# Node update of a graph layer, taken tile by tile: raw x is multiplied and its row factor applied after the product, and u is transposed instead of the aggregate

**Profile.** How to read it: one execution, slowest core, us unless ns; L and a number is a source line. 1 busy time by engine, 2 the same in 40 slices (tenths; PEclk the granted TensorE clock), 3 DMA queues, 4 the chain that set the end, 5 groups by cost and what they waited for, 6 DMA issues and landing times.

```text
span 1227.5 us, 18878 instructions
## 1 busy us (share of the span) xinstructions
PE 1132.5 (92%) x5343; PEld 909.3 (74%) x5343; DVE 818.5 (67%) x1640; ACT 852.5 (69%) x1376; POOL 622.9 (51%) x743
## 2 busy tenths in 40 slices
PE   0769999999999999999579999999999999999994
PEld 0658888888888888877334688888888888888872
DVE  3657767677676776566638577777777777777763
ACT  2567678677685776755347778878778878778861
POOL 5330533415244141112101467877778778778777
PEclk9979999999999999999679999999999999999998
DMA  8798423324233241242630645656655656655533
GB/s 229 241 341 298 94 54 72 90 44 92 47 79 79 55 92 25 27 116 39 117 80 1 166 108 142 185 156 177 171 153 140 175 157 175 174 159 141 140 107 93
DMA packets 85821, 154.42 MB, mean 126 GB/s; under 512 B 45505, under 2 KB 48775, under 8 KB 78018
## 3 DMA queue, kind: packets, MB, share of 16 engines
q1 hardware_dynamic: 51214, 122.96, 35.7%
q0 software_dynamic: 34560, 30.90, 12.3%
HBM read 100.68 MB, written 52.97 MB: 125 GB/s over the span
## 4 chain that ended last, share of the span: by engine, by line
PE 86%; DVE 4%; ACT 3%; POOL 3%; issue 2%; DMA 2%; POOLq 0%; SPq 0%; DVEq 0%; ACTq 0%
PE bank L1706 33%; PE bank L1748 18%; PE bank L1988 18%; PE bank L1710 5%; PE bank L1984 3%; PE bank L2040 1%; PE bank L1939 1%; PE bank L1930 1%; POOL rows L694 1%; DMA rows<-in_x_dram,dst_cur 1%; PE bank L1774 1%; PE bank L1835 1%; POOL yb L780 1%; DMA xraw<-in_x_dram 1%; PE bank L1775 1%
## 5 line engine op out<-in xcount | busy, mean ns | idle before, releaser
L704 POOL DMA_INDIRECT message_sums<-zsum,sum_row_i x36 | 73.7, 2046 | 204.0 <-DMA message_sums<-zsum,sum_row_i 152.2
L1748 PE MATMUL bank<-fTh,W1h 128*128 128x500 f32 x360 | 139.7, 388 | 2.4 <-DVE fTl L1188 2.4
L1706 PE MATMUL bank<-W4h,uTh 128*125 128x512 f32 x320 | 132.2, 413 | 0.0
L1988 PE MATMUL bank<-xTh,W3ah 128*128 128x500 f32 x320 | 131.3, 410 | 0.0
L796 POOL TENSOR_TENSOR xnb<-xraw,b_bc 125x512 f32<-125x512 f32 x80 | 103.8, 1297 | 49.8 <-DVE Pex L1550 49.8
L1706 PE MATMUL bank<-W4h,uTl 128*125 128x512 f32 x320 | 126.3, 395 | 0.0
L1706 PE MATMUL bank<-W4l,uTh 128*125 128x512 f32 x320 | 126.2, 394 | 0.0
L1988 PE MATMUL bank<-xTh,W3al 128*128 128x500 f32 x320 | 125.8, 393 | 0.0
L1988 PE MATMUL bank<-xTl,W3ah 128*128 128x500 f32 x320 | 125.2, 391 | 0.0
L1748 PE MATMUL bank<-fTh,W1l 128*128 128x500 f32 x320 | 124.7, 390 | 0.0
L1748 PE MATMUL bank<-fTl,W1h 128*128 128x500 f32 x320 | 124.4, 389 | 0.0
(11 more groups left out here) (291 smaller groups left out, 3195.5 us busy)
## 6 DMA issues: line engine op xcount, KB each, us to landing
message_sums<-b_bc SPq DMA_DIRECT2D x20, 1024.0 KB, 11.1
xraw<-in_x_dram SPq DMA_DIRECT2D x40, 448.0 KB
agg<-message_sums SPq DMA_DIRECT2D x20, 896.0 KB
ob<-in_x_dram SPq DMA_DIRECT2D x20, 896.0 KB
out_dram<-ob SPq DMA_DIRECT2D x20, 896.0 KB
steps_in<-sums_by_time SPq DMA_DIRECT2D x60, 62.5 KB
attr<-in_edge_attr_dram SPq DMA_DIRECT2D x20, 125.0 KB
drow_i<-in_dst_dram SPq DMA_DIRECT2D x10, 244.1 KB
```

The costliest lines, as they stand in the source:

```text
L704: nc.gpsimd.indirect_dma_start(message_sums[:, :], bass.IndirectOffsetOnAxis(ap=(sum_row_last if last else sum_row_i)[:, q:q + 1], axis=0) ...
L1706: op = nc.tensor.matmul(to, l, r, start=(m == 0), stop=(m == len(passes) - 1))
L1748: op = nc.tensor.matmul(banks[m][:, 0:R], l, r, start=(n == 0), stop=(n == len(passes) - 1))
L1988: op = nc.tensor.matmul(banks[m][:, 0:R], l, r, start=False, stop=(n == len(passes) - 1))
```

**Old kernel.**

- median of 3 runs: 1230.02 us (1229.99 to 1231.08)
- the profiled execution's own time: 1229.24 us
- its span in the profile: 1227.5 us
- TensorE busy: 1132.5 us (92%)
- VectorE busy: 818.5 us (67%)
- ScalarE busy: 852.5 us (69%)
- GpSimd busy: 622.9 us (51%)
- mean granted TensorE clock: 0.969 of full speed
- busy from 900 to 1000 us: TensorE, VectorE, ScalarE, GpSimd: 100.0, 72.3, 79.5, 79.3 us
- TensorE busy from 1200 to 1228 us: 11.3 us

**Task.**

```python
xn = layernorm(x)                                   # mean and variance of each row
agg = segment_sum(messages(xn, src, dst, attr), dst)
u = mish(concat([xn, agg]) @ W3 + b3)
y = xn + u @ W4 + b4
x1 = x + layernorm(y) * gamma + beta
out = x1 + ode(layernorm(x1))                       # steps of the sequence, a linear map at the end
```

**Patch.** W3's upper half is centred once, in the edge stage: its mean over the input features is taken from it (four multiplications, one subtraction), and the result goes to HBM and comes back. A row of raw x times that matrix, times the row's 1/deviation, equals the normalised row times W3. So in the node stage raw x is transposed, the product has the rows on the partitions, one tile at a time, and VectorE makes z = product * factor + aggregate in one new operation on each tile. u then has the rows on the partitions and is transposed on TensorE ahead of the second product. ScalarE still normalises x, now only for the sum x + u W4. The transposes of the aggregate are gone. The second product follows two tiles behind the first. Loads of x for the output and the stores go by half groups, the last group's stores by tiles, and the last group's final sum is made on VectorE. The normalisation of the first group ahead of the node stage, and VectorE's refinement of it, are taken out; GpSimd makes the factors.

```diff
+        centred = sums_by_time.rearrange("h n -> (h n)")[0:D * D].rearrange("(p k n) -> p k n", p=128, k=KD)
+        node_pieces = [(centred, W3ah[:, :, :], W3al[:, :, :]), (W4v, W4h[:, :, :], W4l[:, :, :])]
...
-        LOOP = (4, NN - 4)
+        LOOP = (2, NN - 4)
         PRE = S
+        TURNED_FIRST = 2
...
+            sp.wait_ge(s["split_lo"], PIECE_LO[3])
+            sp.dma_start(staging[1], W3av).then_inc(s[STAGED[1]], 16)
...
+            sp.wait_ge(s["centred_made"], 1)
+            sp.dma_start(centred, zsum[:, :, :]).then_inc(s["centred_out"], 16)
...
+            def x_again(j, b, h):
+
+                w, done = slice(2 * h, 2 * h + 2), s[OB_IN[b][h]]
+                sp.dma_start(ob[0:SPLIT, b, w], x_rows[j, 0:SPLIT, w]).then_inc(done, 16)
+                sp.dma_start(ob[SPLIT:P, b, w], x_rows[j, SPLIT:P, w]).then_inc(done, 16)
+
+            def store(j, b, w):
+                sp.dma_start(out_rows[j, SPLIT:P, w], ob[SPLIT:P, b, w]).then_inc(s["stored"], 16)
+                sp.dma_start(out_rows[j, 0:SPLIT, w], ob[0:SPLIT, b, w]).then_inc(s["stored"], 16)
...
+                        else:
+                            sp.wait_ge(s["an_max"], NC)
+                        x_again(i, c, g)
+                    if has(j, 0, -2 * S):
+                        if has(j, 0, -S):
+                            sp.wait_ge(s["o_added"], S * (j - 2) + 2 * h + 2)
+                            store(j - 2, b, slice(2 * h, 2 * h + 2))
+                        else:
+                            for w in (2 * h, 2 * h + 1):
+                                sp.wait_ge(s["yx_done"], S * (j - 2) + w + 1)
+                                store(j - 2, b, w)
+
             run_nodes(sp, nodes)
-            sp.wait_ge(s["stored"], 32 * NN)
+            sp.wait_ge(s["stored"], 32 * (2 * (NN - 1) + S))
 
...
+            def x_norm(c, w, m):
+
+                f = (w + 1) % S
+                if isinstance(m, int) and m < PRE:
+                    act.wait_ge(s["pre_rstd"], 4)
+                else:
+                    act.wait_ge(s["xf_done"], m - PRE + 1)
+                act.wait_ge(s["xt_up"], m + 1)
+                nc.scalar.activation(xraw[:, c, w, :], xraw[:, c, w, :], ACT.Identity, bias=shift[:, f, 0:1],
+                                     scale=rstd[:, f, 0:1]).then_inc(s["xn_done"], 1)
+
...
                 for q in range(S):
                     n, k = S * j + q, q % 2
+                    if has(j, q, -2):
+                        act.wait_ge(s["t_up"], n - 1)
+                        if has(j, q, -4):
+
+                            act.wait_ge(s["y_up"], n - 3)
+                        nc.scalar.activation(uTh[:, k], turned_of(4), ACT.Copy).then_inc(s["ut_hi"], 1)
+                    if has_x(j, q, 1, TURNED_FIRST):
+                        act.wait_ge(s["p_up"], n)
+                        x_high(1 - k, n + 2, 3 - k)
+                    if has(j, q, -4):
+                        m, w, f = n - 4, q, (q + 3) % S
+                        act.wait_ge(s["yf_done"], m + 1)
+                        nc.scalar.activation(yb[:, w, :], yb[:, w, :], ACT.Identity, bias=shift[:, f, 1:2],
+                                             scale=rstd[:, f, 1:2]).then_inc(s["yn_done"], 1)
+                    if isinstance(j, int) and j == 0 and q == 0:
+                        x_norm(0, 0, 0)
+                    if has(j, q, 1):
+                        x_norm(*slot(b, q, 1), n + 1)
+                    if isinstance(j, int) and j == 1 and q == 0:
+                        checked_steps()
                     if has(j, q, 0):
-                        act.wait_ge(s["nz_up"], n + 1)
+                        act.wait_ge(s["z_done"], n + 1)
                         if has(j, q, -2):
 
                             act.wait_ge(s["u_done"], n - 1)
-                        nc.scalar.activation(mish[:, k, :], banks[q][:, 0:R], ACT.Exp).then_inc(s["ne_done"], 1)
-                    if has_x(j, q, 4):
-                        c, w = slot(b, q, 4)
-                        x_high(c, w, n + 5)
-                    if has(j, q, 0):
+                        nc.scalar.activation(mish[:, k, :], zb[:, k, :], ACT.Exp).then_inc(s["ne_done"], 1)
                         act.wait_ge(s["ne_done"], n + 1)
-                        nc.scalar.activation(mish[:, k, :], mish[:, k, :], ACT.Square, bias=high_col[:, :],
+                        nc.scalar.activation(mish[:, k, :], mish[:, k, :], ACT.Square, bias=high_col[0:P, :],
                                              scale=HIGH).then_inc(s["nq_done"], 1)
                         act.wait_ge(s["nq_done"], n + 1)
-                        nc.scalar.activation(mish[:, k, :], mish[:, k, :], ACT.Ln, bias=half_col[:, :],
+                        nc.scalar.activation(mish[:, k, :], mish[:, k, :], ACT.Ln, bias=half_col[0:P, :],
                                              scale=0.5 / HIGH ** 2).then_inc(s["nl_done"], 1)
                         act.wait_ge(s["nl_done"], n + 1)
                         nc.scalar.activation(mish[:, k, :], mish[:, k, :], ACT.Exp, scale=-1.0).then_inc(s["nr_done"], 1)
-                    if has_x(j, q, 5):
-                        c, w = slot(b, q, 5)
-                        f = (q + 3) % S
-                        act.wait_ge(s["xf_done"], n + 2)
-                        nc.scalar.activation(xraw[:, c, w, :], xraw[:, c, w, :], ACT.Identity, bias=shift[:, f, 0:1],
-                                             scale=rstd[:, f, 0:1]).then_inc(s["xn_done"], 1)
-                    if has(j, q, 0):
-                        act.wait_ge(s["u_done"], n + 1)
-                        if has(j, 0, -2 * S):
-
-                            act.wait_ge(s["y_up"], S * (j - 1))
-                        nc.scalar.activation(uTh[:, b, q, :], u[:, k, :], ACT.Copy).then_inc(s["ut_hi"], 1)
-                    if has(j, q, -6):
...
+            dve.wait_ge(s["mean_up"], 1)
+            nc.vector.tensor_tensor(zsum[:, :, :], zsum[:, :, :], banks[4][:, :].unsqueeze(1).to_broadcast([128, KD, D]),
+                                    ALU.subtract).then_inc(s["centred_made"], 1)
...
                     if isinstance(j, int) and j == 0 and q == 0:
                         offsets()
-                    if has_x(j, q, 4):
-                        c, w = slot(b, q, 4)
-                        x_low(c, w, n + 5)
-                    if has_x(j, q, 6, PRE + 2):
-                        c, w = slot(b, q, 6)
-                        wait_apart(dve, s[X_IN[c][w // 2]], loads_by_parity(j + (q + 6) // S, c))
-                        nc.vector.bn_stats(stats[:, q, 0, :], xraw[:, c, w, :]).then_inc(s["xs_done"], 1)
-                    if has(j, q, 0):
-                        dve.wait_ge(s["nr_done"], n + 1)
-                        if has(j, q, -2):
-
-                            dve.wait_ge(s["ut_lo"], n - 1)
-                        nc.vector.scalar_tensor_tensor(u[:, k, :], mish[:, k, :], 1.0, banks[q][:, 0:R], ALU.subtract, ALU.mult,
+                    if has(j, q, -1):
+                        dve.wait_ge(s["nr_done"], n)
+                        nc.vector.scalar_tensor_tensor(zb[:, 1 - k, :], mish[:, 1 - k, :], 1.0, zb[:, 1 - k, :], ALU.subtract, ALU.mult,
                                                        reverse0=True).then_inc(s["u_done"], 1)
-                    if has_x(j, q, 6, PRE + 2):
-                        wait_apart(dve, s["xs_done"], n + 7)
-                        nc.vector.bn_aggr(mv[:, q, 0, :], stats[:, q, 0, :]).then_inc(s["xv_done"], 1)
-                    if has(j, q, -5):
-                        m = n - 5
-                        c, w = slot(b, q, -5)
+                    if has(j, q, -2):
+                        dve.wait_ge(s["ut_hi"], n - 1)
+                        nc.vector.tensor_tensor(uTl[:, k], turned_of(4), uTh[:, k].bitcast(f32), ALU.subtract).then_inc(s["ut_lo"], 1)
+                    if has_x(j, q, 1, TURNED_FIRST):
+                        x_low(1 - k, n + 2, 3 - k)
+                    if has(j, q, -3):
+                        m = n - 3
+                        w = (q + 1) % S
                         dve.wait_ge(s["y_up"], m + 1)
                         dve.wait_ge(s["xnb_done"], m + 1)
-                        if has(j, q, -9):
+                        if has(j, q, -7):
 
                             dve.wait_ge(s["yx_done"], m - 3)
-                        nc.vector.tensor_tensor(yb[:, w, :], banks[5 + w % 2][0:P, :], xnb[:, c, w, :], ALU.add).then_inc(s["y_added"], 1)
-                        dve.wait_ge(s["y_added"], m + 1)
+                        nc.vector.tensor_tensor(yb[:, w, :], banks[5 + (w % 2)][0:P, :], xnb[:, w, :], ALU.add).then_inc(s["y_added"], 1)
+                    if has(j, q, 0):
+                        dve.wait_ge(s["p_up"], n + 1)
+                        if q == 0:
+                            wait_apart(dve, s[AGG_IN[b]], loads_by_parity(j, b))
+                        if not has_x(j, q, 0):
```

(155 more changed lines are left out.)

155 lines of the change are left out of this document (75 added, 80 removed).

**Outcome.** The kernel now needs 4.7% more time.

The kernel after the change takes 1289.84 us (median of 4 runs, 1283.46 to 1293.96) beside 1230.01 us before on the same chip: ratio 1.0472, 95% interval 1.043 to 1.0515. It is 60 us slower. The forecast was 1227 us.

A forecast was written before the change was run, and what follows sets the result against it. TensorE was taken to bound the node stage (6.63 us a tile, 80 tiles, 530 us). Ring +5, filling +4, end -12, centring +3, first normalisation -1 sum to -1; likeliest 1227 us, range 1216 to 1241.

The forecast's parts named there:

- The ring: Node stage, per tile: z, mish, u to next z take some 6.1 us, under TensorE's 6.63; 5 us allowed in 80 tiles.
- strongest way to the other side: Node stage: semaphore waits lengthen the ring to 6.8 us on average, pacing all 80 tiles; +14 us, 1240 us; slower 0.35 overall.
- the ring takes 8.1 us and what that leaves over is barely recovered in the next three tiles: Node stage, once in four tiles: ODE-sum splits add 1.10 and 1.06 us, leaving over 1.5 us; 5 us allowed in all.
- TensorE's own work: Node stage: same 24 multiplications, eight transposes, one ODE product a tile; twelve grow, one switch goes; 0 us changed.
- The end: After the last first product: lag cut from five to two and a 256 KB last store save 12 us.
- The centring, the start and the filling: Edge-stage centring costs 3 us, leaving out the first group's normalisation gives back 1 us, filling the pipeline costs about 4 us.

**Why the prediction was wrong.**

The main cause of the 60 us: tile by tile, the four steps of mish and the operations that VectorE does in order became one ring (z, mish, u, the split of u, the next z) of some 6.1 us under TensorE's 6.65 us (in one tile after, z began at 1030.93 us and the last operation ahead of the next z ended at 1037.22, 6.3 us), and things that had slack before came to stand in it once in every group of four tiles. Those are the split of the ODE sums on ScalarE and VectorE, the transfers that they wait for, and, through GpSimd and ScalarE, the second load of x. A group turned in 29.8 us instead of 26.4, which over 17 groups is 58.6 us. With the splits cut to one column (from the fifth group on, so that the ODE term of most rows is not computed) and both the ODE loads and the second load of x issued early, a group turned in 26.7 us, TensorE never waited from 800 to 1200 us, and the kernel took 1238.8 us instead of 1289.8. From there the parts do not add up singly: with only the ODE loads early it took 1264.8 us, with only the splits cut 1264.9, with both of these 1249.8, and the early second load of x, on top of both, took off the last 11 us.

- **The ring was named, and priced far too low.** The prediction saw the ring and the splits in it, and allowed 5 us; 58.6 us were measured in the steady part. Its strongest way to the other side, a ring of 6.8 us a tile and 1240 us, had the right place but not the right cause: the ring was too long once in four tiles, by waits and collisions, and not by the length of semaphore waits in every tile, and 29.8 / 4 is 7.45 us a tile.
- **The step that failed is "the ring takes 8.1 us and what that leaves over is barely recovered in the next three tiles".** The step put the once-in-four-tiles extra at 1.10 and 1.06 us (6.1 us and these two make 8.26, not 8.1; that small slip is not what failed). In one group of the profile after, u came 4.3 us after mish was ready: 1.1 us of waiting for the transfers, 1.1 us, and 2.0 us. So the ring took about 10.4 us in such a tile, 3.8 us above TensorE's 6.65, where about 0.55 us can be recovered in each of the next three. By these numbers some 2.1 us a group are left over (an estimate), and TensorE stood still for 2.1 us a group on average. It took durations from a schedule in which the splits met nothing, and left out three things, below.
- **Transfers lost their slack.** GpSimd's x + b4 ran two tiles ahead before and in the same tile after, and the queue of SyncE, which works in order, waits for it before it loads x and then the ODE sums. In one group before, the last ODE load was issued at 913.81 us and first used at 924.58, 10.8 us later; after, it was issued at 1017.25 and wanted at 1024.27, and landed at 1025.24. Issuing these loads first, alone, gave 25 us back (1264.8 us), though not by the wait alone: the splits also met GpSimd at another time.
- **VectorE and GpSimd block each other.** u read a PSUM bank before and reads two SBUF tiles now, as the split always did. Before, no split of the node stage began inside a GpSimd addition or multiplication, and all took 1.03 to 1.07 us. After, 10 of the 20 began inside one and took 1.86 to 2.12 us. In eight of the others GpSimd's operation began second, and it was GpSimd that took 1.8 to 2.1 us instead of 1.3. With all loads issued early and full splits VectorE came second in every group of the steady part, and the kernel stayed at 1288.0 us, 23 us above the run with the ODE loads alone first. "SBUF — State Buffer" in the Trainium skill, section "SBUF: two separate sides", says that VectorE with two SBUF inputs and a GpSimd operation that reads SBUF take turns on a shared pair of ports, which one instruction holds from beginning to end. The trace agrees: with all loads early, the split that began at 1022.70, in a GpSimd operation that ran until 1023.84, took 1.98 us, 0.2 us less than the 1.14 us left of that one and 1.05 us of its own; with 0.69 and 0.44 us left, in the run with the ODE loads alone first, a split took 1.52 and 1.29 us.
- **The clock made each wait dearer.** In the same group TensorE stood still for 2.24 us and then ran 12 multiplications in 4.20 us instead of 2.79, for the most part at the lower of its two clocks (granted clock 0.65 from 1030.74 to 1034.94 us), so that this wait cost 1.4 us more. On average it was less: TensorE stood still for 31.0 of 440 us, 2.1 us a group, and a group took 3.1 us more than where nothing waits, which leaves, as an estimate, about 1 us a group for the clock. With the ODE loads alone first, TensorE's waits for u were 1.0 us at most from 740 to 1180 us, and the granted clock from 800 to 1200 us read 1.00.
- **TensorE's own work was said to be unchanged, and nearly was.** Where nothing waits, a group takes 26.7 us after and 26.4 us before, some 0.3 us a group or 5 us in all: the 12 multiplications that grew from 500 to 512 columns take 2.79 us instead of 2.73, and the eight transposes of a tile take 0.86 us in both, so no gain from the saved switch is to be seen.
- **The end brought 2.8 us, not 12.** From the start of the last multiplication of the last first product to the end it is 38.7 us before and 27.6 us after, 11.2 us less. But six second products followed that point before and three follow it now, so 8.4 us of this is work done earlier, where the forecast took two products off (5.6 us). (Counted from the last split but one, the end brought 1.3 us; that split began 1.5 us earlier against TensorE's work than before.) The forecast also left out that the last tiles' ODE products and final sums still lag by seven and eight tiles. In the drain they take turns through one bank:

```profile
1278.33 0.70 DVE ob L1705
1279.03 0.14 issue
1279.17 0.49 PE bank L2068
1279.66 0.02 issue
1279.68 0.70 DVE ob L1705
...
1282.42 0.80 PE bank L2068
1283.23 0.02 issue
1283.25 0.70 DVE ob L1705
1283.95 0.04 issue
1284.00 0.80 PE bank L2068
1284.80 0.02 issue
1284.82 0.70 DVE ob L1705
...
1285.62 0.69 DVE ob L1709
```

  The last second product was done at 1275.0 us, and the last sum at 1286.3.
- **Start and filling were about right.** The centring, the start and the filling were put at 6 us (4, 3 and -1). At the second group's split the kernel after is 13.0 us late with 8.4 us more work done, which leaves 4.6 us. The parts were not measured one by one.

With the splits cut and all these loads early the kernel was still 0.5% slower than before (7.0 us). Most of that, 5.6 us, lies in three groups ahead of the stretch in which nothing waits. Whether any schedule with full splits comes near this time stays open: with the splits one tile later the kernel took 1347.3 us, and 1265.2 with the loads early too, since TensorE waits for the sum behind them.

**What to carry to other kernels.**

When a stage is cut into finer pieces, draw the ring of one piece through all engines, and then put into it everything that these engines do only once in several pieces, with the waits in front of it. An extra of 4.3 us every fourth tile, in a ring with 0.5 us of slack a tile, cost 3.1 us on every occurrence here, with every engine but TensorE busy 69% of the span or less. Look too at what set the slack of each transfer (here an addition that ran two tiles ahead), because a lag cut from five to two takes it away from the queues as well.

A wait can also keep two operations apart. Early loads made GpSimd punctual and thereby put it beside VectorE's two-input operations; so judge such an edit by the durations of the operations that it lets meet, not by the wait that it removes.

**What was not expected of the hardware.**

- An operation of VectorE on two SBUF tiles went from 1.05 to 1.98 us, and another from 0.69 to 1.61 us, when it began inside an addition or multiplication of GpSimd; where GpSimd began second, its operation went from 1.3 to as much as 2.12 us. The sum of y, with one input in PSUM, took 0.66 to 0.68 us on average in every run.
- A pause of TensorE of 2.24 us was followed by a low clock in which 12 multiplications of 512 columns took 4.20 us instead of 2.79. The run with waits of at most 1.9 us in each group (1288.0 us) still had a granted clock of 0.97 from 740 to 1180 us; the one with waits of 1.3 us at most (1265.2 us) kept 1.00.
- Transfers that SyncE issued within 4 us behind loads of x and of the aggregate took about 8 us from issue to landing: 7.99 us for the last ODE load after the change, and 8.63 us for the second load of x with the splits cut and the ODE loads early.
